# Three phase seams of an RWKV and attention stack on one Trainium2 core: the next phase's first loads, norm, splits and first group done in the phase before

## The chip, the cores and the metric

The kernel runs on one core of a Trainium2 chip. The metric is device time in microseconds (us) of one execution; before the change the median of three runs is 2033.02 us (2028.38 to 2036.36).

## The reference, cut to what matters

Inputs are `x` (8 batches x 256 rows x 512 channels), a context `ctx` of the same shape and two masks, all float32. Two layers follow each other:

```
# layer 0: RWKV block
xa  = LN(x, ln1);  sx = shift(xa, state[1]) - xa
xw, xk, xv, xr, xg = five mixes of xa and sx (tanh of a small product)
r, k, v = xr@Wr.T, xk@Wk.T, xv@Wv.T;  g = silu(xg@Wg.T);  w = exp(-exp(...))
out_l = r_l . (faaaa * k_l v_l^T + s);  s = k_l v_l^T + w_l * s     # scan over 256 rows
x = x + (groupnorm(out) * g) @ Wo.T                                # "time mix"
xc = LN(x, ln2);  sxc = shift(xc, state[0]) - xc
x = x + sigmoid((xc + sxc*fmaa_r) @ fWr.T) * (relu((xc + sxc*fmaa_k) @ fWk.T)**2 @ fWv.T)   # "channel mix"
# layer 1
x = x + self_attention(LN(x)) @ w_ao;  x = x + cross_attention(LN(x), ctx) @ w_co
x = x + gelu(LN(x) @ w1 + b1) @ w2                                 # MLP, 2048 hidden channels
```

## The kernel before

Four phases run one after another over the same 8 batches, with `x` going through HBM between them: `time_mix`, `channel_mix`, `attentions` (self attention, then cross attention) and `mlp`. Each phase opens a block with a program written out by hand for each engine: SP (SyncE) issues nearly all loads, ACT (ScalarE), DVE (VectorE), POOL (GpSimd) and PE (TensorE) compute, and semaphores order them. What stands first in an engine's program runs first; an engine that waits holds up all that is written behind the wait. Between two phases `end_phase` clears the semaphores and all engines meet at a barrier.

In `time_mix` (lines 261 to 1105) one step handles one batch in 8 units of half a head group. A unit is a 1 MB tile (`tm_unit`) into which SP loads v rows from HBM, each row broadcast to 16 partitions (`load_unit`, L434); there are four such tiles (`RING`), so unit u+4 is loaded once PE has summed unit u. POOL multiplies it by k (`unit_kv`, L707) and writes its first column (L710), DVE runs four scans over it (`unit_scan`, L599) and multiplies it by r (`unit_read`, L606), and PE sums it (`unit_part`, L982). Between the units the engines do the rest of the previous batch's output: ACT takes a square root and places the result (`place_rstd`, L810), PE spreads it (`spread_rstd`, L1007), DVE multiplies by it (`norm_apply`, L616, ahead of the reads of units 3 and 4) and gates (L622). In the last step there is no next batch, so the work of that next batch is missing; `finish` does the last batch's output. "Read 3" below is the DVE multiplication of unit 3 in the last step.

In `channel_mix` (from L1108) `first()` loads batch 0 and the three weights, DVE normalises the batch (L154 to L195), PE turns it (L207), ACT scales it (L218), and each product runs as three float32r products of high and low parts (`split_product`, L256 to L258). The parts come from `SplitWeights`: SP loads a chunk of half a weight (512 KB) into a staging tile (L242), ACT copies it to the high part (L246), DVE subtracts to get the low part (L250). The k product comes first, then the turn of the next batch, the r product and the v product.

`attentions` ends with `finish`: its last head pairs, its last output rows, and the first two of the MLP's four groups of hidden channels for batch 0 (`ff_hidden`, `ff_pre`). `mlp` then begins with the third group. For every group, DVE squares and scales (L2238, L2240), POOL multiplies (`cube`, L2306), ACT takes the tanh (L2358), DVE makes the high and low parts of the gelu (L2247, L2250, L2252) and PE does the output product (`output`). In the first batch DVE and ACT also split ten chunks between the groups: two of the second weights, two of the first weights' last quarter, and six more of the second weights. The output product of group g waits for its chunks:

```
output(n, 0)              # behind split.done 2 in the first batch
hidden(n, 3)              # behind split.done 4
output(n, 1)              # 6
ln.tensor_turn(pe, n + 1)
output(n, 2)              # 8
hidden(n + 1, 0); output(n, 3)   # 10
```

## Time and profile before

| | us |
|---|---|
| median of 3 runs (lowest, highest) | 2033.02 (2028.38, 2036.36) |
| the profiled execution, its own time | 2025.65 |
| its span in the profile | 2023.9 |
| PE busy | 1851.8 (91%) |
| DVE busy | 1584.7 (78%) |
| ACT busy | 970.2 (48%) |
| POOL busy | 490.5 (24%) |
| mean granted PE clock | 0.965 |

The profile is of one execution. Busy time is the time in which an engine runs instructions; a row of the timeline gives start, duration, engine, line, instruction, what it writes and reads, and in brackets how long the engine sat idle before it and what ended that. The phases end, as seen by the first instruction of the next one, at about 691.6 (time mix), 868 (channel mix) and 1636 us (attentions).

### The profile page before, as it was taken

To read this page: it belongs to the slowest core of one execution; us is meant where nothing else is said; L and a number is where in the kernel's file an instruction comes from. 1 tells how busy PE (TensorE), PEld (TensorE's weight loads), DVE (VectorE), ACT (ScalarE), POOL (GpSimd) and SP (SyncE) were. 2 spreads that over 40 slices of the span, in tenths; PEclk is the share of its full clock that TensorE was granted. 3 is DMA by queue.
4 is the path that set the end of the run, shared out by engine and by line. 5 is a ranking of instruction groups with operands and counts; after the bars stand their busy time and mean duration, and the time that the engine had idled before them with its cause. 6 is when DMAs were issued, how large, how long until landed. Compare 5 with 4: busy or idle time off the path is not lost. (4 is left out here: it accounts for less than half of the span.)

```text
span 2023.9 us, 34384 instructions
## 1 busy us (share of the span) xinstructions
PE 1851.8 (91%) x12938; PEld 1486.4 (73%) x12938; DVE 1584.7 (78%) x2713; ACT 970.2 (48%) x2376; POOL 490.5 (24%) x238
## 2 busy tenths in 40 slices
PE   9889899999986589989999999999999878999998
PEld 7657567567653388877888887788778667988997
DVE  4899999999999377657787778778878676666664
ACT  2323323323321254557777778777777732323221
POOL 0354554544545000010010011111111032333221
PEclk9989999999997899989999999999999888999999
DMA  5455555555553323310110113111112230000000
GB/s 199 111 125 137 141 137 142 140 135 133 147 126 113 121 83 112 115 59 12 43 53 33 53 48 110 48 48 48 48 59 79 84 120 22 21 22 22 22 22 21
DMA packets 65397, 167.65 MB, mean 83 GB/s; under 512 B 9552, under 2 KB 20688, under 8 KB 56400
## 3 DMA queue, kind: packets, MB, share of 16 engines
q1 hardware_dynamic: 60880, 157.06, 26.7%
q10 hardware_dynamic: 4352, 8.39, 1.2%
q8 instruction: 103, 1.69, 0.4%
q14 instruction: 62, 0.51, 0.1%
HBM read 140.27 MB, written 25.17 MB: 82 GB/s over the span
## 5 line engine op out<-in xcount | busy, mean ns | idle before, releaser
L707 POOL TENSOR_TENSOR tm_unit<-tm_unit,tm_kT 128x2040 f32<-128x2040 f32 x64 | 266.5, 4165 | 354.8 <-DVE tm_unit L606 215.2
L1826 ACT ACTIVATE at_prob<-at_low,at_low_min 128x256 f32<-128x256 f32 x512 | 253.6, 497 | 167.6 <-DVE at_low_min L1638 162.8
L599 DVE TENSOR_TENSOR_SCAN tm_unit<-tm_wide,tm_unit 128x512 f32<-128x512 f32 x256 | 291.7, 1201 | 0.3
L256 PE MATMUL shared_banks<-shared_lnT_hi,shared_w_hi 128*128 128x256 f32 x896 | 259.0, 289 | 5.0 <-ACTq L2363 2.7
L1630 DVE TENSOR_TENSOR at_low<-shared_banks,at_mask_neg 128x512 f32<-128x512 f32 x256 | 164.6, 685 | 125.4 <-PE shared_banks L1965 108.8
L258 PE MATMUL shared_banks<-shared_lnT_hi,shared_w_lo 128*128 128x256 f32 x896 | 254.0, 284 | 0.0
L257 PE MATMUL shared_banks<-shared_lnT_lo,shared_w_hi 128*128 128x256 f32 x896 | 254.0, 284 | 0.0
L1638 DVE CUSTOM_DVE_ANT_0 at_low<-at_low,at_mask_add 128x256 f32<-128x256 f32 x512 | 208.4, 462 | 0.0
L1762 POOL TENSOR_TENSOR at_res<-at_res,at_bo 128x1024 f32<-128x1024 f32 x16 | 39.1, 2441 | 630.4 <-DMA at_res<-x_stage 630.4
L256 PEld LDWEIGHTS shared_banks<-shared_lnT_hi,shared_w_hi 128*128 128x128 f32 x896 | 172.1, 192 | 12.9 <-issue 3.1
L257 PEld LDWEIGHTS shared_banks<-shared_lnT_lo,shared_w_hi 128*128 128x128 f32 x896 | 172.3, 192 | 1.0
L258 PEld LDWEIGHTS shared_banks<-shared_lnT_hi,shared_w_lo 128*128 128x128 f32 x896 | 172.2, 192 | 0.0
L606 DVE TENSOR_TENSOR tm_unit<-tm_unit,tm_rT 128x2048 f32<-128x2048 f32 x64 | 150.6, 2353 | 0.1
L1975 PE MATMUL shared_banks<-shared_fixed,at_prob 128*128 128x128 f32 x1024 | 135.8, 276 | 10.4 <-ACT at_probT L1834 10.4
L2306 POOL TENSOR_TENSOR ff_gel<-ff_gel,shared_stage 128x1024 f32<-128x1024 f32 x32 | 80.5, 2516 | 262.6 <-DVE ff_gel L2240 262.6
L1834 ACT ACTIVATE at_probT<-shared_banks 128x512 f32<-128x512 f32 x256 | 136.2, 584 | 2.5 <-PE shared_banks L1975 2.5
L1975 PEld LDWEIGHTS shared_banks<-shared_fixed,at_prob 128*128 128x128 f32 x1024 | 119.1, 143 | 20.4 <-issue 11.6
L982 PE MATMUL tm_ps<-tm_unit,tm_pick 128*32 128x256 f32 x1024 | 76.4, 417 | 55.4 <-DVE tm_unit L606 55.3
L256 PE MATMUL shared_banks<-ff_w_hi,ff_hid_hi 128*128 128x512 f32 x256 | 105.0, 410 | 17.1 <-DVE ff_w_lo L250 9.3
L257 PE MATMUL shared_banks<-ff_w_lo,ff_hid_hi 128*128 128x512 f32 x256 | 104.0, 406 | 0.0
L258 PE MATMUL shared_banks<-ff_w_hi,ff_hid_lo 128*128 128x512 f32 x256 | 103.4, 404 | 0.0
L2358 ACT ACTIVATE ff_gel<-ff_gel 128x1024 f32<-128x1024 f32 x32 | 33.9, 1060 | 141.7 <-POOL ff_gel L2306 141.7
(247 smaller groups left out, 4429.1 us busy)
## 6 DMA issues: line engine op xcount, KB each, us to landing
tm_unit<-v_rows SPq DMA_DIRECT2D x64, 1024.0 KB
at_x<-x_stage SPq DMA_DIRECT2D x16, 512.0 KB, 4.5
at_res<-x_stage SPq DMA_DIRECT2D x16, 512.0 KB
x_stage<-at_res SPq DMA_DIRECT2D x16, 512.0 KB
shared_stage<-in_w SPq DMA_DIRECT2D x12, 512.0 KB, 4.5
cm_x<-x_stage SPq DMA_DIRECT2D x9, 512.0 KB, 5.5
tm_x<-in_x SPq DMA_DIRECT2D x8, 512.0 KB, 16.1
tm_res<-in_x SPq DMA_DIRECT2D x8, 512.0 KB, 11.7
```

The lines of the kernel that those rows point to most:

```text
L256: pe.matmul(out, a[0], b[0], start=start, stop=False)
L257: pe.matmul(out, a[0], b[1], start=False, stop=False)
L258: return pe.matmul(out, a[1], b[0], start=False, stop=stop)
L599: r = dve.tensor_tensor_scan(buf[:, i, :], decays, buf[:, i, :], 0.0, ALU.mult, ALU.add)
L606: dve.tensor_tensor(buf[:, :, :], buf[:, :, :], rT[par][:, c, :].unsqueeze(1).broadcast_to([P, UW, L]), ALU.mult)\
L707: pool.tensor_tensor(buf[:, :, 1:L], buf[:, :, 1:L], kT[par][:, c, 1:L].unsqueeze(1).broadcast_to([P, UW, L - 1]), ALU.mult)\
L1630: dve.tensor_tensor(low[h % LIVE][:, :, :], ps_score[h % 2][:, :, :], mask_neg[m][:, :, :], ALU.mult)\
L1638: r = dve.tensor_tensor_reduce(low[h % LIVE][:, t, :], low[h % LIVE][:, t, :], mask_add[m][:, t, :], 1.0, 3.0e38, ALU.add, ALU.min, low_mi ...
L1826: r = act.activation(prob[h % LIVE][:, t, :], low[h % LIVE][:, t, :], ACT.Exp, bias=low_min[h % LIVE][:, t:t + 1], scale=-1.0, accum_out=r ...
L1834: act.activation(probT[h % TURNED][:, :, :], ps_turn[h % 2][:, :, :], ACT.Copy).then_inc(probT_done.sem, 1)
L1975: r = pe.transpose(ps_turn[h % 2][:, k, t * P:(t + 1) * P], prob[h % LIVE][:, t, k * P:(k + 1) * P], ident)
L2306: pool.tensor_tensor(gel[g % 2][:, :, :], gel[g % 2][:, :, :], pre[g % 2][:, :, :], ALU.mult)\
```

## The change

At the seam from time mix to channel mix, a `Bridge` of SBUF tiles outlives the time mix. Time mix's tiles for the v, k and r weights, two of its three mixed tiles and one k tile lie there, and the parts of the channel mix's k and r weights and its normalised batch 0 are laid over them. In the time mix's last step SP loads the four chunks of fWk and fWr into tiles that are free by then, behind the load of unit 5 and ahead of those of units 6 and 7; ACT copies the high parts behind `g_out` (chunks 0 and 1, ahead of `place_rstd`) and behind the widening for unit 4 (chunks 2 and 3); DVE subtracts the low parts in `finish`. In the same step batch 0 of the channel mix (loaded in step 5) gets its moments on DVE (at units 1 and 4), is normalised on ACT, turned on PE and scaled on ACT into the k tile. `channel_mix` starts at the mix of batch 0 and splits only fWv. At the seam from attentions to MLP, a `Tail` keeps the attention's q, k and source tiles: ACT and DVE split the first two chunks of the second weights over q and k in the attention's `finish`, all of group 0's gelu is done there, two more chunks are staged for the MLP, and the MLP's first batch starts with group 1 and splits eight chunks instead of ten.

```diff
@@ time_mix, SP
+                rows = x_in[n, :, :] if n < B else x_out[0, :, :]
+                sp.dma_start(x[par][:, :, :], rows.rearrange("(t p) c -> p t c", p=P)).then_inc(x_loaded.sem, 16)
+
+            def load_next(chunk, free):
+                sp.wait_ge(free.sem, free.all(B - 1))
+                sp.sem_inc(passed.sem, 1)
+                split.sync_load(sp, chunk)
...
                 load_unit(n, par, RING + 1)
-                if third_next:
+                if n + 3 <= B:
                     load_x(n + 3, 1 - par)
+                if n + 3 == B:
+                    for tile, name in ((bridge.vecs, "chan_vecs"), (bridge.prev, "prev0")):
+                        sp.dma_start(tile[:, :, :], weights[name]).then_inc(next_in.sem, 16)
+                if not next_batch:
+                    load_next(0, mix_scaled)
+                    load_next(1, now_ps)
+                    load_next(2, ln.normed_done)
+                    load_next(3, proj_ps)
                 for u in range(RING + 2, UNITS):
                     load_unit(n, par, u)
@@ time_mix, DVE
+                    if not next_batch:
+                        if u == 1:
+                            ln.vector_moments(dve, B, 0, with_eps=False)
+                        if u == 4:
+                            norm_input(B)
...
             def finish(n):
+                for i in range(4):
+                    split.vector_lo(dve, i)
                 norm_rstd(n)
@@ time_mix, ACT
+            def next_turned_out(part):
+
+                act.wait_ge(next_in.sem, 32)
+                act.wait_ge(kv_done.sem, kv_done.all(B - 2))
+                act.wait_ge(rkf_done.sem, rkf_done.all(B - 2))
+                ln.scalar_out(act, B, part, before=None if part else (bridge.kT, bridge.prev, 0),
+                              scale=bridge.vecs[:, 0, :], shift=bridge.vecs[:, 1, :],
+                              out=lambda c: bridge.kT[:, c, 1:L + 1])
+
+            def next_weights(chunks):
+                act.wait_ge(proj_ps.sem, proj_ps.all(B - 1))
+                for i in chunks:
+                    split.scalar_hi(act, i)
...
+                if not next_batch:
+                    ln.scalar_std(act, B, eps[:, 0:1])
                 g_out(n, par)
+                if not next_batch:
+                    next_weights((0, 1))
                 if prev_batch:
                     place_rstd(n - 1)
                 if next_batch:
                     v_out(n + 1, 1 - par)
                 widen(n, par, 2)
+                if not next_batch:
+                    next_weights((2, 3))
@@ time_mix, PE
-                    if second_next and u == 6:
-                        ln.tensor_turn(pe, n + 2, 0)
+                    if (second_next or not next_batch) and u == 6:
+                        ln.tensor_turn(pe, n + 2 if next_batch else B, 0)
@@ channel_mix, SP
-                for i in range(6):
+                credit(sp, [x_loaded])
+                for i in range(2):
                     split.sync_load(sp, i)
@@ channel_mix, DVE
             def first():
-                norm(0, 0)
-                for i in range(2):
-                    split.vector_lo(dve, i)
                 mix(0)
                 mixed_lo(0, "k", k_ps)
                 mixed_lo(0, "r", r_ps)
-                for i in range(2, 6):
+                for i in range(2):
                     split.vector_lo(dve, i)
@@ attentions, DVE
             def finish(n):
                 invert_sums(n, n % 2)
+                for i in (14, 15):
+                    resplit.vector_lo(dve, i)
                 normalise(n)
                 mixed_low(n, 1)
+                ff_square()
                 for t in range(TT):
                     residual(n, t)
+                ff_gelu()
@@ attentions, ACT
                 for h in range(NH - 4, NH):
                     prob_copy(n, h)
+                    if h % 2:
+                        next_weights(n, (14 + (h - NH + 4) // 2,), score_ps)
                 for g in (2, 3):
                     raw_copy(n, g)
                 mixed_high(n, 1)
-                for g in range(2):
-                    ff_pre(g)
+                ff_pre(0)
+                act.wait_ge(ff_cube_done.sem, 1)
+                act.activation(tail.src[:, :, :], tail.src[:, :, :], ACT.Tanh, scale=0.7978845608028654)\
+                   .then_inc(ff_tanh_done.sem, 1)
+                ff_pre(1)
@@ mlp, DVE
             def first():
-                square(0, 0)
-                for i in range(2):
+                square(0, 1)
+                for i in range(4):
                     split.vector_lo(dve, i)
 
             def step(n, par, first=False):
-                gelu(n, 0)
-                square(n, 1)
-                if first:
-                    for i in range(2, 4):
-                        split.vector_lo(dve, i)
+                if not first:
+                    gelu(n, 0)
+                    square(n, 1)
                 gelu(n, 1)
@@ mlp, PE
                 hidden(n, 2)
+                output(n, 0)
                 if first:
                     pe.wait_ge(split.done.sem, 2)
-                output(n, 0)
+                hidden(n, 3)
                 if first:
                     pe.wait_ge(split.done.sem, 4)
-                hidden(n, 3)
-                if first:
-                    pe.wait_ge(split.done.sem, 6)
                 output(n, 1)
```

The first place is ACT in the last step of the time mix; `tm_gT` and `tm_g_half` are the gate (L783 and L784 before), `tm_rstd_quarters` is `place_rstd`, `tm_wide` is the widened decay that the scans of units 4 and 5 read. Before:

```order
L798 ACTIVATE tm_head_rstd<-tm_ps_turn,tm_eps 128x64
L783 ACT_TABLE_LOAD
L783 ACTIVATE tm_gT<-tm_ps 128x1024
L784 ACTIVATE tm_g_half<-tm_ps 128x1024
L810 ACTIVATE tm_rstd_quarters<-tm_head_rstd 32x64 x4
L776 ACTIVATE tm_wide<-tm_decay_e 128x2x255
L822 ACTIVATE tm_y_sb<-tm_y_sb,tm_vecs 128x256 x4
```

And with the change:

```order
L850 ACTIVATE tm_gT<-tm_ps 128x1024
L851 ACTIVATE tm_g_half<-tm_ps 128x1024
L283 ACTIVATE bridge_w_part<-tm_shift 128x1024
L283 ACTIVATE bridge_w_part<-tm_rkf 128x1024
L877 ACTIVATE tm_rstd_quarters<-tm_head_rstd 32x64 x4
L843 ACTIVATE tm_wide<-tm_decay_e 128x2x255
L283 ACTIVATE bridge_w_part<-tm_x 128x1024
L283 ACTIVATE bridge_w_part<-tm_mixed 128x1024
L889 ACTIVATE tm_y_sb<-tm_y_sb,tm_vecs 128x256 x4
```

The copies of chunks 0 and 1 now stand between the gate and `place_rstd`, those of chunks 2 and 3 between the widening and the scaling.

The second place is SP in the same step, with the change; the four chunk loads stand behind the load of unit 5 (the row ahead of them) and ahead of units 6 and 7, and the 5 loads in the first row are units 0 to 4:

```order
L486 DMA tm_unit<-v_rows 128x1x2048 x5
L492 DMA tm_res<-in_x 128x2x512
L486 DMA tm_unit<-v_rows 128x1x2048
L279 DMA tm_shift<-in_fWk 128x1024
L279 DMA tm_rkf<-in_fWk 128x1024
L279 DMA tm_x<-in_fWr 128x1024
L279 DMA tm_mixed<-in_fWr 128x1024
L486 DMA tm_unit<-v_rows 128x1x2048 x2
```

Before, units 5 to 7 followed each other with nothing between them.

The third place is DVE at the start of the MLP, up to the gelu of group 2, with the change (`ff_gel` is group 1, `tail_src` group 2):

```order
L2346 MEMSET ff_half 128x2
L2367 TENSOR_TENSOR ff_gel<-shared_stage 128x1024
L2369 TENSOR_SCALAR ff_gel<-ff_gel 128x1024
L287 TENSOR_TENSOR shared_w_lo<-shared_stage,shared_w_hi 128x1024 x2
L287 TENSOR_TENSOR ff_w_lo<-ff_stage,ff_w_hi 128x1024 x2
L2376 SCALAR_TENSOR_TENSOR ff_hid_hi<-ff_gel,shared_stage 128x1024
L2379 SCALAR_TENSOR_TENSOR ff_gel<-ff_gel,shared_stage 128x1024
L2381 TENSOR_TENSOR ff_hid_lo<-ff_gel,ff_hid_hi 128x1024
L2367 TENSOR_TENSOR tail_src<-shared_stage 128x1024
L2369 TENSOR_SCALAR tail_src<-tail_src 128x1024
L287 TENSOR_TENSOR ff_w_lo<-shared_stage,ff_w_hi 128x1024 x2
```

Before, a square, a pair of low parts and a whole gelu of group 0 stood ahead of the square of group 1; now the square of group 1 comes first, and both of the first pairs of low parts follow it.

## Rows read from the trace of the kernel before

**Rows 1.** The page, busy time of each engine, its share, instructions.
```profile
PE 1851.8 (91%) x12938; PEld 1486.4 (73%) x12938; DVE 1584.7 (78%) x2713; ACT 970.2 (48%) x2376; POOL 490.5 (24%) x238
```
**Rows 2.** Windows: stretch, length, busy (instructions) by engine, PE clock, DMA share, GB/s.
```profile
576.00:590.00 14.00, 11.20 (x53) 6.85 (x51) 13.97 (x11) 1.44 (x2) 5.72 (x3) 1.00 0.44 106
615.00:620.00 5.00, 4.25 (x61) 2.72 (x59) 5.00 (x5) 2.15 (x3) 3.19 (x2) 1.00 0.84 154
```
**Rows 3.** Timeline of DVE, last step: read 3, scans 4 and 5, read 7.
```profile
625.83 5.05 DVE L606 TENSOR_TENSOR tm_unit<-tm_unit,tm_rT 128x2048 f32<-128x2048 f32 x1
631.02 4.57 DVE L599 TENSOR_TENSOR_SCAN tm_unit<-tm_wide,tm_unit 128x512 f32<-128x512 f32 x4
639.32 4.57 DVE L599 TENSOR_TENSOR_SCAN tm_unit<-tm_wide,tm_unit 128x512 f32<-128x512 f32 x4
...
659.69 2.29 DVE L606 TENSOR_TENSOR tm_unit<-tm_unit,tm_rT 128x2048 f32<-128x2048 f32 x1
```
**Rows 4.** Timeline of ACT, last step: second part of the gate, place_rstd.
```profile
620.37 1.02 ACT L784 ACTIVATE tm_g_half<-tm_ps 128x1024 f32<-128x1024 f32 x1
621.27 1.03 ACT L810 ACTIVATE tm_rstd_quarters<-tm_head_rstd 32x64 f32<-32x64 f32 x4
```
**Rows 5.** Timeline of POOL and SP, last step: units 4 and 5, residual, load of unit 5.
```profile
624.92 3.81 POOL L707 TENSOR_TENSOR tm_unit<-tm_unit,tm_kT 128x2040 f32<-128x2040 f32 x1 [6.73 <-DMA tm_unit<-v_rows]
633.21 3.81 POOL L707 TENSOR_TENSOR tm_unit<-tm_unit,tm_kT 128x2040 f32<-128x2040 f32 x1 [2.28 <-DMA tm_unit<-v_rows]
614.40 0.39 SPq L440 DMA_DIRECT2D tm_res<-in_x  x1
618.68 0.59 SPq L434 DMA_DIRECT2D tm_unit<-v_rows  x1
```
**Rows 6.** DMA issues of 612 to 628 us, and of the page: count, KB, us to landing.
```profile
tm_res<-in_x SPq DMA_DIRECT2D x1, 512.0 KB, 11.9
...
shared_stage<-in_w SPq DMA_DIRECT2D x12, 512.0 KB, 4.5
```
**Rows 7.** Timeline of PE, last step: the spreading for norm_apply of units 3 and 4.
```profile
622.36 1.13 PE L1007 MATMUL tm_ps_turn<-tm_rstd_quarters,tm_head_out 128*128 128x256 f32 x4 [0.36 <-ACT tm_rstd_quarters L810]
633.81 1.59 PE L1007 MATMUL tm_ps_turn<-tm_rstd_quarters,tm_head_out 128*128 128x256 f32 x4
```
**Rows 8.** Timeline, the channel mix's start: DVE and PE.
```profile
691.63 0.06 DVE L1218 MEMSET cm_half<- 128x2 f32 x1 [14.12 <-PEq L65]
704.10 1.22 DVE L1229 TENSOR_TENSOR cm_shift<-cm_xc 128x1024 f32<-128x1024 f32 x1 [1.85 <-ACT cm_xc L218]
709.85 0.55 PE L256 MATMUL shared_banks<-cm_xk_hi,cm_wk_hi 128*128 128x256 f32 x1 [7.85 <-issue]
719.16 0.34 PE L207 MATMUL shared_banks<-shared_fixed,cm_ln_normed 128*128 128x128 f32 x1 [1.74 <-DVE cm_ln_normed L195]
```
**Rows 9.** Timeline of DVE and PE, the MLP's first batch.
```profile
1636.96 1.23 DVE L2238 TENSOR_TENSOR ff_gel<-shared_stage 128x1024 f32<-128x1024 f32 x1 [0.95 <-DVEq L73]
1638.83 4.56 DVE L250 TENSOR_TENSOR ff_w_lo<-shared_stage,ff_w_hi 128x1024 fp32r<-128x1024 f32 x2
1649.11 1.22 DVE L2238 TENSOR_TENSOR ff_gel<-shared_stage 128x1024 f32<-128x1024 f32 x1
1656.84 2.02 ACT L246 ACTIVATE ff_w_hi<-shared_stage 128x1024 fp32r<-128x1024 f32 x2
1673.73 1.22 DVE L2252 TENSOR_TENSOR ff_hid_lo<-ff_gel,ff_hid_hi 128x1024 fp32r<-128x1024 f32 x1
1681.29 0.80 PE L256 MATMUL shared_banks<-ff_w_hi,ff_hid_hi 128*128 128x512 f32 x1 [7.35 <-DVE ff_w_lo L250]
1700.77 1.22 DVE L2258 SCALAR_TENSOR_TENSOR ff_x<-shared_banks,ff_x 128x1024 f32<-128x1024 f32 x1 [2.04 <-PE shared_banks L258]
```
**Rows 10.** Timeline of DVE and ACT, the attention's tail.
```profile
1629.70 0.69 DVE L1685 TENSOR_TENSOR at_res<-at_res,shared_banks 128x512 f32<-128x512 f32 x1 [2.11 <-PE shared_banks L258]
1634.01 0.84 ACT L1911 ACTIVATE shared_stage<-shared_banks,shared_ff_b 128x256 f32<-128x256 f32 x2 [2.04 <-PE shared_banks L258]
```

More of the change, by code:

```diff
@@ L876, in step @@
                         turned_out(n + 2, part)
+                if not next_batch:
+                    for part in range(2):
+                        next_turned_out(part)
                 if next_batch:
@@ L2103, in _, with mlp @@
             over_two_layers(start, step, finish)
-def mlp(nc, held, x_in, x_out, weights, shared):
+def mlp(nc, held, x_in, x_out, weights, shared, tail):
     GROUPS = FF // C
@@ L2284, in step @@
                 gelu(n, 3)
-                if first:
-                    for i in range(8, 10):
-                        split.vector_lo(dve, i)
                 square(n + 1, 0)
@@ L2376, in step @@
                 tanhs(n, GROUPS - 1)
-                if first:
-                    for i in (8, 9):
-                        split.scalar_hi(act, i)
                 pre_copy(n + 1, 0)
```

231 lines of the change are left out of this document (147 added, 84 removed).

## The prediction

> **What bounds the kernel.** I read the page first: PE is busy 91% of the span [rows 1], so time can come only from stretches where PE waits, and the seams between phases are such stretches. The timelines of the two changed seams come next, then, since the first seam buys its gain with work moved into the time mix, the timeline and the DMA rows of that phase's last step.
>
> The channel mix opens at 691.63, and PE's first product starts at 709.85 [rows 8]; ahead of it stand the load, norm, turn, scaling and split. The first turn after that product waits 1.74 us more for DVE. In the MLP's first batch DVE is the pace: the output product of group 2 starts at 1681.29 after 7.35 us of waiting for low parts, although the gelu it needs was done at 1673.73 + 1.22 = 1674.95 [rows 9]. The end of that batch, at 1700.77, is followed by 323 us in which PE waits 1.1 us in all, so what is won before it is kept.
>
> In the last step of the time mix DVE sets the end: read 7 ends at 659.69 + 2.29 = 661.98 [rows 3]. It is paced by unit loads: POOL waits 6.73 us for unit 4 and 2.28 us for unit 5, which land at 624.92 and 633.21 [rows 5].
>
> **The channel mix's start, 13.1 us off.** From the shift to PE's first product the path is 709.85 - 704.10 = 5.75 us [rows 8], and it stays: shift, mix, high, low. The mix can now start as soon as DVE has counted its semaphores up; the MLP shows 0.95 us for that behind its own memset [rows 9]. So PE starts at 691.63 + 0.06 + 0.95 + 5.75 = 698.4 instead of 709.85: 11.4 us. DVE reaches the next norm earlier against PE too, by the first norm and two pairs of low parts that are gone, so the 1.74 us go: 13.1. No more: the gaps of the later turns recur in every second batch and belong to the loop.
>
> **The MLP's first batch, 14.0 us off.** Before, DVE takes from 1636.96 to 1649.11 for the square, a pair of low parts and the gelu of group 0, and from there 25.84 us to the end of the gelu of group 2 [rows 9]. Now the second part starts at 1636.96 and has one more pair in it, 4.56 us at the row's price (with POOL working beside it). The gelu of group 2 ends at 1636.96 + 25.84 + 4.56 = 1667.4, and its chunks (4 and 5) are split before the norm, so nothing else holds the output product of group 2: 1681.29 - 1667.4 = 13.9, say 14.0. PE is then through output(0,0), hidden(0,3), output(0,1) and the turn, all of which it can do earlier, as group 0's parts and second weights lie ready; it waits some 5 us again ahead of output(0,2), and I leave that product's own length and all behind it as they were (19.4 us to 1700.77): the low parts of the next norm are due at about 1675, inside it.
>
> **The attention's tail, at nothing.** DVE gets two subtractions, a square and three gelu instructions, ACT two copies and a tanh, POOL one product. The subtractions stand in DVE's wait for the inverse; the square stands ahead of a wait for PE; the gelu comes behind the last residual, which ends at 1629.70 + 0.69 = 1630.39 [rows 10], and costs 3 x 1.23 and gaps, to 1634.2, while ACT's last bias copies run to 1634.01 + 0.84 = 1634.85. The cover is 0.7 us; if it goes, each microsecond above it costs one. SP's two more loads are behind the residual load and ahead of the store, which waits for DVE anyway.
>
> **The time mix's last step, 12.0 us on.** This is the price of the first gain. SP issues the four chunks right behind unit 5 (618.68 [rows 5]), so at about 619.3 to 621. The like of them is the residual load, 512 KB on the same queue, issued at 614.40 behind unit 4: it took 11.9 us [rows 6] and landed at 626.3, that is 1.4 us after unit 4. Where no unit is ahead, such a load lands in 4.5 us [rows 6]. So a load queued behind a unit waits for it. Unit 5 lands at 633.21 and each chunk 1.4 us later: chunk 1 at 636.0. The chunks' packets on idle DMA engines slow the unit in flight; that isn't shown alone, so it lies between nothing and 3 us (in 615 to 620, when half of the residual load ran beside unit 4, the engines' share was 0.84 and they moved 154 GB/s [rows 2]); I take 1.0, near the lower end, since the unit is half through: 637.0.
>
> ACT reaches the copy of chunk 0 at 620.37 + 1.02 = 621.4 [rows 4] and is held to 638.1 (637.0 plus the second copy). Behind it stands `place_rstd`, which ran at 621.27 before. It takes 1.03 us [rows 4], PE's spreading 1.6 [rows 7], norm_apply 0.6: DVE begins read 3 at about 641.4 and ends it at 643.7, where it ended at 625.83 + 5.05 = 630.88 [rows 3], 12.8 later. From there the rest took 31.1 us to 661.98, 0.8 of it a read slowed beside POOL (scans 4 and 5 start 8.3 us apart [rows 3]); DVE no longer waits for units, so I take 30.3. Sum: 12.8 - 0.8 = 12.0 us. The other additions hide: the two statistics and their sums on DVE (1.5 us) lie in this wait, unit 6 falls back by the four chunks (4 x 1.4 = 5.6 us) and is needed about 11 us later than before, the turns on PE lie in its waits for reads, and the four subtractions of `finish` (4.9 us) fit between read 7 and the reciprocal, 5.6 us before. The x load of step 5 is one as in the steps before it.
>
> **Sum.** 13.1 + 14.0 - 12.0 = 15.1 us. The profiled execution's own time is 2025.65, so it would be 2010.5; the median of the runs lies 7.4 above that execution, and against it the forecast is 2033.0 - 15.1 = 2017.9 us.
>
> **Rivals.**
>
> *A, the chunks land early.* They take the 4.5 us of rows 6, ACT copies them by 626, and `place_rstd` is 5 us late where DVE had a wait for unit 4. For it: nothing but that row; against it: the 11.9 us. What is left is the delay of units 6 and 7, about 2.5 us in place of 12.0: 2033.0 - 24.6 = 2008.4. The Trainium skill, page DMA: Bandwidth & Descriptors, section Bandwidth, has a load of 1 MB at 6.15 us; by it a unit issued at 618.68 would be in by 625 and the outcome would be near this rival's. The trace disagrees for these loads: unit 5 landed 14.5 us after its issue [rows 5].
>
> *B, the MLP stays late.* ACT splits chunks 4 and 5 ahead of the tanh of group 2. They are issued at about 1643.4 as before, and all that the trace says of their landing is that the copy at 1656.84 did not wait [rows 9]. If they land only then, pair, norm and gelu move by up to 5 us: gain 10.1, 2022.9. Against it: 4.5 us is the usual landing.
>
> *C, slower than before.* The place is ACT's hold in the last step. If the packets of all four chunks mix with unit 5 and all move at the slowest rate I find for units (106 GB/s [rows 2]), 1.05 + 4 x 0.52 MB behind 624.92 take 29.7 us, and chunk 1 lands at 654.6, not 637.0. The price is 29.6 instead of 12.0 and the time 2033.0 + 2.5 = 2035.5. It decides from a landing at 652. Against it: the residual load came 1.4 us behind its unit.
>
> **Chances.** Half a per cent, 10.2 us, is about what a measurement of this kernel can tell from no change. The forecast has 0.62 (its terms, with 0 to 3 us of slowing, 2 us on the MLP and 2 on the rest, put three quarters of that beyond 0.5% faster), A 0.18, B 0.15, C 0.05. Faster by over 0.5%: 0.68; within: 0.28; slower: 0.04. The range takes A's 2008.4 and B with the slowing: 2007 to 2025.
>
> **What would show it.** In the last step: ACT idle some 13 to 15 us ahead of its first chunk copy, released by the DMA of a chunk; DVE idle about as long ahead of norm_apply; read 7 ending some 12 us later; POOL's waits for DMA gone behind unit 5. In the channel mix: first product 6.8 us behind the memset. In the MLP: output(0,0) right behind the first group, output(0,2) some 31 us after the phase's memset where it was 45. Wrong would be: ACT's chunk copies at 624 (A), a wait of ACT for DMA in the MLP (B), or a copy of chunk 1 after 650 (C).

## The result

The changed kernel takes 2020.91 us (median of 20 runs, 2015.58 to 2040.12) against 2031.45 us (20 runs, 2024.06 to 2044.74): ratio 0.9948, 95% interval 0.9933 to 0.9964. That is 10.5 us less (7.3 to 13.6), where 15.1 were forecast, and 2020.9 us, where 2017.9 was, inside the range of 2007 to 2025. Half a per cent is 10.2 us: the gain is 0.52%, and its interval, 0.36% to 0.67%, takes in the bound that I set for "faster", so on which side of it the change lies is not settled. The forecast was made on the median of three runs, 2033.02; the median of 20 is 1.6 us lower. That is luck on my side: the time is 3.0 us off the forecast, the gain 4.6. The profiled execution has 2024.48 us of its own, a span of 2021.0, so the two profiles differ by less (2.9 us in span) than the medians do; no term below is read from the difference of the spans.

Busy times of the changed kernel (compare [rows 1]):

```profile
PE 1853.4 (92%) x12938; PEld 1486.9 (74%) x12938; DVE 1576.2 (78%) x2712; ACT 973.2 (48%) x2379; POOL 484.7 (24%) x237
```

**The time mix's last step**, timeline of ACT (answers to [rows 4]; `bridge_w_part<-tm_shift` is the copy of chunk 0):

```profile
620.40 1.02 ACT L851 ACTIVATE tm_g_half<-tm_ps 128x1024 f32<-128x1024 f32 x1
641.00 1.06 ACT L283 ACTIVATE bridge_w_part<-tm_shift 128x1024 fp32r<-128x1024 f32 x1 [19.58 <-DMA tm_shift<-in_fWk]
642.20 1.06 ACT L283 ACTIVATE bridge_w_part<-tm_rkf 128x1024 fp32r<-128x1024 f32 x1
643.16 1.03 ACT L877 ACTIVATE tm_rstd_quarters<-tm_head_rstd 32x64 f32<-32x64 f32 x4
```

DVE, POOL and SP in the same step (answer to [rows 3, 5]): norm_apply, read 3 and read 7; units 4 and 5; the loads of unit 5 and of chunk 0:

```profile
646.36 0.69 DVE L676 TENSOR_TENSOR tm_y_sb<-tm_y_sb,tm_ps_turn 128x512 f32<-128x512 f32 x1 [18.74 <-PE tm_ps_turn L1099]
646.96 2.28 DVE L666 TENSOR_TENSOR tm_unit<-tm_unit,tm_rT 128x2048 f32<-128x2048 f32 x1
...
677.43 2.29 DVE L666 TENSOR_TENSOR tm_unit<-tm_unit,tm_rT 128x2048 f32<-128x2048 f32 x1
```

```profile
629.24 3.81 POOL L774 TENSOR_TENSOR tm_unit<-tm_unit,tm_kT 128x2040 f32<-128x2040 f32 x1 [6.28 <-DMA tm_unit<-v_rows]
649.39 3.81 POOL L774 TENSOR_TENSOR tm_unit<-tm_unit,tm_kT 128x2040 f32<-128x2040 f32 x1 [16.20 <-DVE tm_unit L666]
```

```profile
618.53 0.59 SPq L486 DMA_DIRECT2D tm_unit<-v_rows  x1
619.24 0.38 SPq L279 DMA_DIRECT2D tm_shift<-in_fWk  x1
```

The hold is there, at the place that was forecast: ACT waits 19.58 us for chunk 0, `place_rstd` runs at 643.16, DVE waits 18.74 us for what follows from it, and POOL, which waited for units before, now waits for DVE. Read 7 ends at 679.72, 17.7 us later than in the profile of before. By the DMA view chunk 0 landed 21.7 us after its issue and chunk 1 22.4 us after its own, so at 640.9 and 642.1.

**The channel mix's start** (answers to [rows 8]): DVE's memset and shift, then PE's first product and its first three turns:

```profile
709.41 0.06 DVE L1307 MEMSET cm_half<- 128x2 f32 x1 [14.16 <-PEq L65]
710.62 1.23 DVE L1318 TENSOR_TENSOR cm_shift<-bridge_kT 128x1024 f32<-128x1024 f32 x1 [1.15 <-issue]
```

```profile
716.33 0.58 PE L293 MATMUL shared_banks<-cm_xk_hi,bridge_w_part 128*128 128x256 f32 x1 [12.17 <-DVE cm_xk_lo L1331]
723.90 1.03 PE L244 MATMUL shared_banks<-bridge_fixed,cm_ln_normed 128*128 128x128 f32 x8
745.03 1.97 PE L244 MATMUL shared_banks<-bridge_fixed,cm_ln_normed 128*128 128x128 f32 x8 [3.23 <-DVE cm_ln_normed L232]
766.28 1.10 PE L244 MATMUL shared_banks<-bridge_fixed,cm_ln_normed 128*128 128x128 f32 x8 [0.51 <-DVE cm_ln_normed L232]
```

The product starts 6.92 us behind the memset (18.22 before) and the first turn waits for nothing. But the second turn now waits 3.23 us, where it waited 1.44 before, and runs at half speed: the windows ahead of that wait and behind it (the number behind POOL's is PE's granted clock) read

```profile
736.00:742.00 6.00, 5.79 (x49) 5.59 (x47) 5.36 (x6) 1.59 (x3) 0.00 (x0) 1.00 0.01 3
745.00:750.00 5.00, 4.97 (x16) 4.30 (x17) 2.13 (x2) 2.16 (x6) 0.00 (x0) 0.50 0.89 305
```

**The MLP's first batch and the attention's tail** (answers to [rows 9, 10]): the last residual and the end of the gelu, ACT's last bias copies; the MLP's memset, its first square, the low parts for group 2's gelu, the end of the batch; PE's output product of group 2:

```profile
1641.43 0.69 DVE L1774 TENSOR_TENSOR at_res<-at_res,shared_banks 128x512 f32<-128x512 f32 x1 [2.11 <-PE shared_banks L295]
...
1644.55 1.23 DVE L1841 TENSOR_TENSOR tail_src_lo<-tail_src,tail_src_hi 128x1024 fp32r<-128x1024 f32 x1
1647.73 0.06 DVE L2346 MEMSET ff_half<- 128x2 f32 x1 [1.96 <-PEq L65]
1649.20 1.23 DVE L2367 TENSOR_TENSOR ff_gel<-shared_stage 128x1024 f32<-128x1024 f32 x1 [1.41 <-DVEq L2350]
...
1678.17 1.23 DVE L2381 TENSOR_TENSOR tail_src_lo<-tail_src,tail_src_hi 128x1024 fp32r<-128x1024 f32 x1
...
1698.55 1.23 DVE L2387 SCALAR_TENSOR_TENSOR ff_x<-shared_banks,ff_x 128x1024 f32<-128x1024 f32 x1 [2.04 <-PE shared_banks L295]
```

```profile
1645.72 0.84 ACT L2028 ACTIVATE shared_stage<-shared_banks,shared_ff_b 128x256 f32<-128x256 f32 x2 [2.04 <-PE shared_banks L295]
...
1659.73 1.06 ACT L283 ACTIVATE ff_w_hi<-shared_stage 128x1024 fp32r<-128x1024 f32 x1 [2.20 <-DMA shared_stage<-in_w]
```

```profile
1679.54 0.76 PE L293 MATMUL shared_banks<-ff_w_hi,tail_src_hi 128*128 128x512 f32 x1 [4.67 <-DVE tail_src_lo L2381]
```

From the memset to the batch's end it is 1698.55 - 1647.73 = 50.82 us, and 1700.77 - 1635.95 = 64.82 before: 14.0 us, as forecast. Group 2's product starts 31.8 us behind the memset (31 forecast, 45.3 before) and waits 4.67 (5 forecast); output(0,0) starts at 1655.77, right behind the first group. In the tail, DVE's last row ends at 1645.78, ahead of ACT's at 1646.56: the cover of 0.7 us held. The memset comes 5.6 us behind the end of the last residual, as before.

### The profile page after: what moved, and what is told of

It reads as the page before. It is cut to its first block and busy times, and to the rows that moved or that the text cites. A ratio compares the mean times of both kernels' runs of the same rounds, so it can differ in the third digit from the quotient of the medians.

```text
span 2021.0 us, 34409 instructions
## 1 busy us (share of the span) xinstructions
PE 1853.4 (92%) x12938; PEld 1486.9 (74%) x12938; DVE 1576.2 (78%) x2712; ACT 973.2 (48%) x2379; POOL 484.7 (24%) x237
## 5 line engine op out<-in xcount | busy, mean ns | idle before, releaser
L1943 ACT ACTIVATE at_prob<-at_low,at_low_min 128x256 f32<-128x256 f32 x512 | 253.6, 497 | 169.0 <-DVE at_low_min L1727 164.0
L1719 DVE TENSOR_TENSOR at_low<-shared_banks,at_mask_neg 128x512 f32<-128x512 f32 x256 | 164.6, 684 | 127.6 <-PE shared_banks L2088 111.0
L1727 DVE CUSTOM_DVE_ANT_0 at_low<-at_low,at_mask_add 128x256 f32<-128x256 f32 x512 | 204.0, 453 | 0.0
L774 POOL TENSOR_TENSOR tm_unit<-tm_unit,bridge_kT 128x2040 f32<-128x2040 f32 x32 | 133.4, 4169 | 214.9 <-DVE tm_unit L666 128.4
L293 PEld LDWEIGHTS shared_banks<-shared_lnT_hi,shared_w_hi 128*128 128x128 f32 x896 | 172.8, 193 | 13.4 <-issue 3.1
L774 POOL TENSOR_TENSOR tm_unit<-tm_unit,tm_kT 128x2040 f32<-128x2040 f32 x32 | 133.3, 4166 | 161.5 <-DVE tm_unit L666 94.4
L1022 PE MATMUL tm_ps<-bridge_mixed,bridge_w 128*128 128x256 f32 x736 | 164.1, 381 | 5.5 <-ACT tm_g_half L851 4.6
L1022 PEld LDWEIGHTS tm_ps<-bridge_mixed,bridge_w 128*128 128x128 f32 x736 | 138.5, 190 | 29.3 <-issue 11.1
L1943 ACT ACTIVATION_READ_ACCUMULATOR at_prob<-at_low,at_low_min 128x1 f32 x512 | 95.9, 187 | 0.0
L1074 PEld LDWEIGHTS tm_ps<-tm_unit,tm_pick 128*32 128x32 f32 x1024 | 29.2, 115 | 84.8 <-DVE tm_unit L666 54.7
```

The source lines that it names most:

```text
L293: pe.matmul(out, a[0], b[0], start=start, stop=False)
L774: pool.tensor_tensor(buf[:, :, 1:L], buf[:, :, 1:L], kT[par][:, c, 1:L].unsqueeze(1).broadcast_to([P, UW, L - 1]), ALU.mult)\
L1022: r = pe.matmul(ps_proj[:, m, :], w_proj[f][:, c, m * P:(m + 1) * P], mixed[SLOT[j]][:, c, :], start=c == 0, stop=c == CT - 1)
L1719: dve.tensor_tensor(low[h % LIVE][:, :, :], ps_score[h % 2][:, :, :], mask_neg[m][:, :, :], ALU.mult)\
L1727: r = dve.tensor_tensor_reduce(low[h % LIVE][:, t, :], low[h % LIVE][:, t, :], mask_add[m][:, t, :], 1.0, 3.0e38, ALU.add, ALU.min, low_mi ...
L1943: r = act.activation(prob[h % LIVE][:, t, :], low[h % LIVE][:, t, :], ACT.Exp, bias=low_min[h % LIVE][:, t:t + 1], scale=-1.0, accum_out=r ...
```

## The experiments

Ten more kernels ran, and the kernel before once more, in three sets. Since executions scatter, each kernel's profile is read by stretches, worked out from the DVE rows of its timeline: the last step of the time mix from the end of read 0 to the end of read 7, the channel mix from memset to memset, and the MLP's first batch from memset to the back end.

| kernel | ratio to before (95%) | last step | channel mix | MLP first batch |
|---|---|---|---|---|
| before | 1 | 55.0 | 177.4 | 64.8 |
| before_again | one run | 61.1 | 178.7 | 64.7 |
| mlp_seam_only | 0.9934 (0.9912 to 0.9956) | 59.2 | 178.4 | 50.9 |
| bridge_only | 1.0013 (0.9991 to 1.0035) | 71.6 | 169.3 | 64.8 |
| the change | 0.9948 (0.9933 to 0.9964) | 73.1 | 169.9 | 50.8 |
| copies_late | 0.9928 (0.9900 to 0.9956) | 70.4 | 169.4 | 51.3 |
| half_ahead | 0.9927 (0.9903 to 0.9951) | 68.7 | 168.8 | 51.3 |
| hold_behind | 0.9978 (0.9956 to 1.0000) | 70.4 | 166.5 | 51.2 |
| loads_behind | 0.9899 (0.9864 to 0.9935) | 60.4 | 169.7 | 51.2 |
| warm_turn | 0.9928 (0.9902 to 0.9953) | 65.6 | 169.0 | 51.3 |
| low_parts_later | 0.9915 (0.9887 to 0.9944) | 64.6 | 166.3 | 51.2 |
| units_first | 0.9886 (0.9848 to 0.9925) | 53.6 | 165.7 | 51.1 |
| units_first_warm | 0.9905 (0.9870 to 0.9939) | 61.1 | 164.6 | 50.9 |

The MLP's and the channel mix's lengths repeat within 1.5 us between kernels that have the same code there, with one exception: hold_behind's channel mix is that of loads_behind and takes 166.5 us, 2.3 to 3.4 less than the others with that code (on the turns, below). The last step does not repeat so well. Its six microseconds of scatter in the kernel before (55.0, 59.2, 61.1) are as large as most effects in it, so that column settles only the large ones. The attentions took 763.4 to 771.2 us with no order by kernel, and read 0 of the last step ended at 606.6 and 613.2 with the change and without it at 607.0, 610.9 and 614.0: nothing is lost ahead of that step.

### The two seams apart

mlp_seam_only has the time mix and channel mix of before, bridge_only the attentions and MLP of before.

> The kernel before with the seam from attentions to MLP alone changed (time mix and channel mix as before). My term for it is 14.0 us: 2017.5 on a median of 2031.5, ratio 0.993. The first MLP batch's end then comes 50.8 us after that phase's memset, as in the changed kernel's trace (before: 64.8). The rival, that the two added copies, subtractions and the gelu lengthen the attention's tail, would leave 12 us or less.

> The kernel before with the seam from time mix to channel mix alone changed. From the spans of the two traces it is 17.8 us dearer in the time mix and 7.5 us cheaper in the channel mix, so 10 us slower than before (2041); from the medians (10.5 us gained in all, 14.0 of it by the other seam) it is only 3 to 4 us slower (2035). The forecast had 1.1 us faster. In its channel mix I expect the second turn to wait 3.2 us again, 20.95 us behind the end of the first k product, and to see whether TensorE's granted clock falls behind that wait as in the changed kernel's trace (0.50 in 745 to 750) or only in that execution.

The MLP seam by itself gains 0.66%, 13.4 us of 2030 (8.9 to 17.9). That agrees with the term; the interval alone would also admit the rival's 12 or less, and it is the rows of the tail above, with its cover of 0.7 us, that speak against a loss there. The bridge by itself gains nothing that can be seen: 2.6 us slower, between 1.8 faster and 7.1 slower. That interval holds the forecast's 1.1 us faster too; what went wrong is read from the profiles. Its channel mix is 169.3 us against 177.4, 178.4 and 178.7, so 8 to 9 us are won there, and its last step is 71.6 us. With the change's own 73.1, the two kernels with this step average 72.4, the three without it 58.4: 13.9 us before rounding. The two lengths together make the bridge some 5 us slower. The second turn waited 3.23 us again and the clock fell to 0.50 again, so that is no accident of one execution:

```profile
751.13 1.97 PE L244 MATMUL shared_banks<-bridge_fixed,cm_ln_normed 128*128 128x128 f32 x8 [3.23 <-DVE cm_ln_normed L232]
771.19 1.10 PE L244 MATMUL shared_banks<-bridge_fixed,cm_ln_normed 128*128 128x128 f32 x8 [0.50 <-DVE cm_ln_normed L232]
```

### What the last step pays for

copies_late takes the hold away and leaves the loads where they are:

```diff
                 g_out(n, par)
-                if not next_batch:
-                    next_weights((0, 1))
...
                 widen(n, par, 2)
-                if not next_batch:
-                    next_weights((2, 3))
...
                     for part in range(2):
                         next_turned_out(part)
+                    next_weights((0, 1, 2, 3))
```

> The changed kernel with ACT's four copies of the next weights' chunks moved behind the scaling of the turned next batch; the chunk loads stay between unit 5 and units 6 and 7. In the changed kernel read 7 ends at 679.7 (before: 662.0). Theory 1 (ACT's hold behind the chunks is the whole price): place_rstd is back at 621 to 622, read 3 ends when it did before (631) or 4 us later with its unit, read 7 ends at 663 to 666, and the time is 14 to 17 us under the changed kernel, about 2005. Theory 2 (the chunks' bytes ahead of units 6 and 7 cost by themselves): the engines that carry the units are busy with the other half of the chunks until about 644.5, so unit 6 lands at 652 and unit 7 at 660, POOL waits for both, read 7 ends near 672, and the gain over the changed kernel is only 7 to 9 us, about 2013. I expect theory 2's number, with the hold gone all the same.

The hold is gone, but the step is hardly shorter: 70.4 us against 73.1 and 71.6. POOL's rows for units 4 to 7 show what took its place:

```profile
629.78 5.01 POOL L774 TENSOR_TENSOR tm_unit<-tm_unit,tm_kT 128x2040 f32<-128x2040 f32 x1 [6.10 <-DMA tm_unit<-v_rows]
640.98 5.33 POOL L774 TENSOR_TENSOR tm_unit<-tm_unit,tm_kT 128x2040 f32<-128x2040 f32 x1 [6.05 <-DMA tm_unit<-v_rows]
654.73 4.51 POOL L774 TENSOR_TENSOR tm_unit<-tm_unit,tm_kT 128x2040 f32<-128x2040 f32 x1 [8.28 <-DMA tm_unit<-v_rows]
662.85 4.51 POOL L774 TENSOR_TENSOR tm_unit<-tm_unit,tm_kT 128x2040 f32<-128x2040 f32 x1 [3.48 <-DMA tm_unit<-v_rows]
```

Every unit is waited for, and unit 6 comes 13.8 us behind unit 5. Theory 2 stands; its number (read 7 near 672) was too kind by 5 us, theory 1's (663 to 666) wrong by 12. So the late units alone cost nearly what hold and late units do together. In the times copies_late is 4 us faster than the change (0.9928 against 0.9948), with intervals that overlap, where 7 to 9 were expected.

loads_behind moves the four loads behind the load of unit 7 in SP's program; half_ahead moves chunks 2 and 3 only. Both have the late copies.

```diff
-                if not next_batch:
-                    load_next(0, mix_scaled)
-                    load_next(1, now_ps)
-                    load_next(2, ln.normed_done)
-                    load_next(3, proj_ps)
                 for u in range(RING + 2, UNITS):
                     load_unit(n, par, u)
+                if not next_batch:
+                    load_next(0, mix_scaled)
+                    load_next(1, now_ps)
+                    load_next(2, ln.normed_done)
+                    load_next(3, proj_ps)
```

> As copies_late, and the four chunk loads are issued behind the load of unit 7 instead of behind unit 5. Theory 1: no further gain over copies_late. Theory 2: the units land as before the change (unit 5 at 633, unit 7 at 645), the chunks after them by 656, read 7 ends at 662 to 664, and the time is 16 to 18 us under the changed kernel: 2003 to 2005, 27 to 29 us under the kernel before.

> Copies late as in copies_late, but only chunks 0 and 1 are loaded ahead of units 6 and 7, chunks 2 and 3 behind unit 7. From the end of read 0 to the end of read 7 of the last step copies_late took 70.4 us and loads_behind 60.4 (the kernel before 55.0, and 59.2 in mlp_seam_only). If the chunks' bytes ahead of the units are the price, half of them cost half: about 65 us, unit 6 about 10 to 11 us behind unit 5 instead of 13.8. If the price is a wait for something else (SP's order, the stage tiles), it stays near 70 or drops to 60 at once.

The last step of loads_behind took 60.4 us, and 65.6 and 64.6 in the two later kernels with the same time mix: 63.5 on average, 7 to 10 us less than with the loads ahead. The kernel's ratio, 0.9899, is 20.5 us less than before (13.2 to 27.6), where 27 to 29 were expected. One reason is that unit 6 was late even so, 10.8 us behind unit 5:

```profile
643.28 3.81 POOL L774 TENSOR_TENSOR tm_unit<-tm_unit,tm_kT 128x2040 f32<-128x2040 f32 x1 [2.45 <-DMA tm_unit<-v_rows]
654.12 4.49 POOL L774 TENSOR_TENSOR tm_unit<-tm_unit,tm_kT 128x2040 f32<-128x2040 f32 x1 [6.89 <-DMA tm_unit<-v_rows]
```

half_ahead is inconclusive: unit 6 came 11.1 us behind unit 5, as expected, but unit 5 itself 12.1 behind unit 4, the step took 68.7 us instead of 65, and its time does not differ from copies_late.

hold_behind shows the hold with the units nearly on time (unit 6 came 9.3 us behind unit 5): loads behind unit 7, the four copies right behind the widening for units 4 and 5.

```diff
                 widen(n, par, 2)
                 if not next_batch:
-                    next_weights((2, 3))
+                    next_weights((0, 1, 2, 3))
```

> Loads behind unit 7 as in loads_behind, but all four copies right behind the widening for units 4 and 5, where ACT must hold until the chunks are in, about 10 us after unit 7. Here the hold stands by itself, with the units on time. Theory: ACT is held until about 656 to 660 in the clock of that trace's last step, the widening for units 6 and 7 and the turned batch come that late, scan 6 waits for it, and the last step from read 0 to read 7 takes 66 to 72 us instead of 60.4. Rival (a hold costs nothing as long as DVE has other units to read): 60 to 62.

```profile
660.57 1.06 ACT L283 ACTIVATE bridge_w_part<-tm_shift 128x1024 fp32r<-128x1024 f32 x1 [25.03 <-DMA tm_shift<-in_fWk]
667.30 1.23 DVE L682 TENSOR_TENSOR tm_yg<-tm_y_sb,tm_gT 128x1024 f32<-128x1024 f32 x1 [13.04 <-ACT tm_y_sb L889]
```

ACT was held for 25.03 us, DVE waited 13.04 us for the scaling that ACT does behind the copies (not for the widening, as expected), and the step took 70.4 us, 7 more than the average of 63.5. One step of 70.4 would not be clear of the scatter, but the times are: 0.9978 (0.9956 to 1.0000) touches none of the intervals of the three kernels with the same loads and late copies (0.9899, 0.9928, 0.9915), although its channel mix was shorter than that of the first two. So a hold does cost when the units are nearly on time: the rival falls. This hold is longer than the change's (25.03 against 19.58 us) and stands at another place, so it gives no price for the change's.

### Units and chunks in flight together

Why were the units late? The windows of loads_behind, first with a unit alone in flight, then with chunks beside it, then a unit alone again, then the chunks' rest alone (the last two numbers are the share of the 16 DMA engines and GB/s):

```profile
636.00:644.00 8.00, 3.17 (x19) 1.72 (x20) 7.86 (x6) 0.60 (x1) 5.55 (x3) 0.66 0.50 142
646.00:657.00 11.00, 1.94 (x16) 0.60 (x16) 11.00 (x8) 4.09 (x7) 4.11 (x3) 0.63 1.00 170
658.00:661.00 3.00, 0.00 (x0) 0.00 (x0) 3.00 (x2) 0.00 (x0) 1.75 (x2) 0.50 0.51 162
662.00:667.00 5.00, 5.00 (x25) 2.80 (x26) 5.00 (x5) 0.92 (x3) 4.96 (x2) 0.61 0.41 162
```

A unit keeps half of the DMA engines busy. Chunks beside it fill the other half, share 1.00, yet the sum rises only from 142 or 162 to 170 GB/s: in this profile most of what the chunks move, the unit loses. In the change the same stretch lies at 622 to 633, then a unit alone, then the chunks' rest, for which ACT was waiting:

```profile
622.00:633.00 11.00, 1.94 (x16) 0.59 (x16) 5.47 (x5) 0.00 (x0) 4.72 (x3) 0.50 0.97 176
634.00:639.00 5.00, 0.00 (x0) 0.00 (x0) 0.00 (x0) 0.00 (x0) 0.00 (x0) 0.50 0.50 125
640.00:644.00 4.00, 0.00 (x0) 0.00 (x0) 0.00 (x0) 2.82 (x6) 0.00 (x0) 0.50 0.52 213
```

The rates scatter: in low_parts_later unit and chunks moved 161 GB/s together, in copies_late 179, and in units_first units without chunks 176 in 628 to 643 and as much as 199 in 636 to 643, at a share of 0.51. In hold_behind, whose chunks were issued from 643.7 on and came in beside unit 6, the rate was higher:

```profile
640.00:650.00 10.00, 4.95 (x26) 2.59 (x30) 9.82 (x10) 0.00 (x0) 4.94 (x3) 0.67 0.78 201
```

So 170 GB/s is no fixed limit, and a single shared rate is not shown. What does hold is the landing of unit 6 behind unit 5, wherever POOL waited for that load: 7.6, 8.1 and 8.4 us without chunks in flight (mlp_seam_only, units_first_warm, before_again), and 9.3 to 13.8 with them (hold_behind 9.3, loads_behind 10.8, half_ahead 11.1, warm_turn 12.3, low_parts_later 12.4, copies_late 13.8). In four of these six the chunks are issued behind unit 7, so it is not their place ahead of unit 6 in SP's program that delays it.

units_first tests this further: SP waits for unit 7 to have landed and only then loads the chunks. It also has the edit of low_parts_later (next section).

```diff
+                    last = unit_loaded[(UNITS - 1) % RING]
+                    sp.wait_ge(last.sem, last.at(n, 16 * ((UNITS - 1) // RING + 1)))
+                    sp.sem_inc(passed.sem, 1)
                     load_next(0, mix_scaled)
```

> On top of low_parts_later: SP holds the four chunk loads until unit 7 has landed, so that no chunk packet moves beside a unit. In loads_behind they moved beside unit 6, which landed 10.8 us behind unit 5 (12.4 in low_parts_later; 7.6 in mlp_seam_only), with the engines' share at 1.00 and 170 GB/s against 0.50 and 142 GB/s for a unit alone. Theory 1 (units and chunks share one bandwidth of about 170 GB/s): unit 6 lands 8 us behind unit 5, read 0 to read 7 takes 55 to 60 us (64.6 in low_parts_later), the chunks land within 10 us behind unit 7 and their copies are done about when read 7 ends, and the time is 3 to 5 us under low_parts_later, ratio near 0.989. Theory 2 (the last step's length varies for other reasons): no change. If the chunks land later than about 5 us behind read 7, the reciprocal waits for them and the gain is gone.

```profile
628.57 3.81 POOL L777 TENSOR_TENSOR tm_unit<-tm_unit,tm_kT 128x2040 f32<-128x2040 f32 x1 [3.91 <-DMA tm_unit<-v_rows]
636.36 3.81 POOL L777 TENSOR_TENSOR tm_unit<-tm_unit,tm_kT 128x2040 f32<-128x2040 f32 x1 [1.72 <-DMA tm_unit<-v_rows]
643.13 4.50 POOL L777 TENSOR_TENSOR tm_unit<-tm_unit,tm_kT 128x2040 f32<-128x2040 f32 x1 [2.82 <-DVE tm_unit L669]
651.07 4.51 POOL L777 TENSOR_TENSOR tm_unit<-tm_unit,tm_kT 128x2040 f32<-128x2040 f32 x1 [2.29 <-DVE tm_unit L669]
```

Units 4 and 5 come 7.8 us apart and POOL waits for DVE at units 6 and 7, no longer for a load. In units_first_warm, with the same loads, POOL waited for all of units 4 to 7, as in before_again, but unit 6 came 8.1 us behind unit 5. The chunks were issued at 646.65 to 648.11, and ACT's first copy at 660.88 did not wait. The last step took 53.6 us, and 61.1 in units_first_warm: on average 57.4, the level of the kernel before (58.4). The time is 2009.19 us, ratio 0.9886 (0.9848 to 0.9925), 23 us less than before, the best of all and better than the change, whose interval it does not touch. Against low_parts_later (0.9915) and loads_behind (0.9899) the intervals overlap, so the 3 to 5 us expected are not shown in the times; in the profiles the average of the last step fell from 63.5 to 57.4, about the size of its scatter.

### The channel mix's turns

low_parts_later makes DVE do a chunk's low part behind the next batch's norm instead of ahead of it:

```diff
                 norm(n + 1, (n + 1) % 2)
+                if n:
+                    split.vector_lo(dve, 1 + n)
                 kk_lo(n)
...
                 else:
                     next_lo()
-                split.vector_lo(dve, 2 + n)
+                    split.vector_lo(dve, 2 + n)
                 back(n, n % 2)
```

> On top of loads_behind: in the channel mix DVE makes the low part of each next-phase chunk behind the norm of the next batch instead of ahead of the output and that norm. Theory 1 (DVE's and ACT's chain from the end of a k product to the turn after the next one sets the pace; from the traces it is about 19.5 us, so two gaps in a row always sum to 1.5 us, and 3.2 us for the first two, with 1.74 + 1.44 before and 0 + 3.23 now): a 1.1 us shorter chain takes 1.1 us off every second gap, the 3.23 us become 2.1, and the channel mix takes 4 to 5 us less (169.7 to 165), or 7 to 8 less if TensorE's granted clock then no longer falls behind the wait. Theory 2 (each turn waits for its own loads or for something else on DVE): the gaps stay and the time with them.

```profile
743.41 1.12 PE L244 MATMUL shared_banks<-bridge_fixed,cm_ln_normed 128*128 128x128 f32 x8 [2.09 <-DVE cm_ln_normed L232]
763.42 1.09 PE L244 MATMUL shared_banks<-bridge_fixed,cm_ln_normed 128*128 128x128 f32 x8 [0.50 <-DVE cm_ln_normed L232]
```

The second turn waits 2.09 us instead of 3.23, by the 1.14 of one subtraction, and the channel mix takes 166.3 us instead of 169.7, 3.4 less where 4 to 5 were expected: later gaps went from 0.50 and 1.05 in turn to 0.50 each, not to the 0.4 per pair of my sum. Of the 3.4 us, 1.2 come from the clock, whose fall cost less here (below). Theory 1 is shown in its kind, that DVE's and ACT's chain sets those turns. The rule is seen without any edit too: before_again's first two turns waited 1.22 and 1.99, before's 1.74 and 1.44, and both pairs sum to 3.2, as do the change's 0 and 3.23. The third profile with that code is an exception: in mlp_seam_only the waits were 2.09 and 0.43, 2.5 in sum; there the clock fell behind the first of them, and the second turn came 21.9 us behind the end of the first k product instead of 20.9 or 21.0.

> The kernel before once more, for a second profile of its time mix. Read 0 to read 7 of the last step took 55.0 us in its profile and 59.2 in mlp_seam_only, whose time mix is the same. If executions scatter, it comes out between 54 and 60, and the profile of before was at the short end; if 55.0 is what the kernel before always does, it is 55.0 again.

It came out at 61.1, just past the end of what was expected; 55.0 is the short end.

warm_turn puts 24 matmuls whose results are overwritten into the 3.23 us, units_first_warm 9 into 2.09:

```diff
                 r.then_inc(k_ps.sem, 1)
+                if n == 1:
+                    ln.turned_free(pe, n + 1, 0)
+                    for _ in range(24):
+                        pe.matmul(ps_turn[:, 0, 0:P], fixed[:, 0, :], fixed[:, 0, :], start=True, stop=True)
                 ln.tensor_turn(pe, n + 1)
```

> On top of loads_behind: 24 extra matmuls of 128x128 (their results are overwritten) fill PE's 3.23 us of idle time ahead of the second turn of the channel mix. If the idle time is what makes the granted clock fall to 0.50 for 5 us behind it, the clock stays at 1.00, the turn takes 1.1 instead of 1.97 us, the r product behind it 5.7 instead of 7.7, and the channel mix is 2.5 to 3 us shorter (169.7 to 167). If the fall has another reason, it stays and the channel mix is as long as in loads_behind or longer by what the extra matmuls overhang (under 1 us).

```profile
749.98 1.04 PE L244 MATMUL shared_banks<-bridge_fixed,cm_ln_normed 128*128 128x128 f32 x8
768.37 1.09 PE L244 MATMUL shared_banks<-bridge_fixed,cm_ln_normed 128*128 128x128 f32 x8 [0.49 <-DVE cm_ln_normed L232]
```

> units_first with 9 extra matmuls of 128x128 in PE's 2.09 us of idle time ahead of the second turn of the channel mix (24 of them took 5.3 us in warm_turn, 0.22 each, so 9 take 2.0). If the idle time is what lets the clock fall, it stays at 1.00 and the channel mix takes 1.5 to 2.8 us less than in units_first (166.3 to 164); if not, it is the same.

In both the clock stayed at 1.00. In warm_turn the second turn to the third is 18.4 us, against 21.2 in loads_behind: the fall cost 2.8 us there, and as much in the change (745.03 to 766.28). In bridge_only, copies_late, half_ahead, low_parts_later and units_first the same distance is 19.9 to 20.1 us, so there it cost only 1.4 to 1.6: the clock came back sooner. hold_behind needed no matmuls: its clock stayed at 1.00 behind a wait of 3.09 us, the distance is 18.45, and that is most of why its channel mix is shorter. The 24 matmuls overhang by 2.0 us, more than the 1 us I had allowed, and so the channel mix is only 0.7 us shorter. The 9 fit, the distance is 18.5 us against 20.1 in units_first, and the channel mix is 164.6 us against 165.7: 1.1 less, where 1.5 to 2.8 were expected. That is too little to see in the times of whole kernels.

## Why the prediction was right, and where it was off

- **The MLP's first batch, -14.0.** Right in size (14.0 in the profiles, 13.4 by the kernel that has this seam alone) and in its working: 31.8 us from the memset to output(0,2). One sign I had named against it, a wait of ACT for DMA in the MLP, did appear (the longest 2.20 us, at 1659.73), and cost nothing, as DVE took up that low part only at 1665.55. Rival B asked for the wrong mark.
- **The attention's tail, 0.** Right, with the cover of 0.7 us in place.
- **The channel mix's start, -13.1: this step failed.** Its first part, 11.4, was 11.3 in the profiles. The 1.74 us of the first turn were counted as won "against PE". They were not: that wait comes from a chain on DVE and ACT that starts at the end of the first k product, and the second turn stands 20.94 us behind that end before (717.42 to 738.36) and 20.97 now (724.06 to 745.03). What isn't waited at the first turn is waited at the second. And behind the doubled wait the granted clock fell, which cost 2.8 us in the change and 1.6 in bridge_only. Counted from the memset, on average over the change and bridge_only against the three profiles without the bridge, the first turn comes 13.1 us earlier (14.8 against 27.9), just as forecast, but the second 11.6, the third 9.4 and the end of the phase 8.6 (169.6 against 178.2). So the term is about -8.6: "so the 1.74 us go: 13.1" is where the step fails, as it took what the first turn gains for what the phase gains.
- **The last step, +12.0.** The mechanism and the place were right; the size is 13.9 by the averages and was 17.7 between the two profiles, of which some is scatter. It is partly luck that 13.9 lies so near to 12.0, as both parts of my sum were too small and they have opposite signs: from the end of read 0 to that of read 3 the step grew by 16.8 us (41.9 against 25.1 on average), where I had 12.8, and from there to the end of read 7 it shrank by 2.9 (30.4, as I had 30.3, against 33.3), where I had 0.8, having only the profile with 31.1 before me. The landing of the chunks was the mis-sized part of the first. Chunk 1 was forecast in at 637.0 and came at 642.1. Unit 3 was already 2.7 us late ahead of any chunk (POOL's rows 616.95 against 614.24), and the slowing of units in flight, taken as 1.0 out of 0 to 3, was more: unit 4 landed 12.3 us behind unit 3 (10.7 before), and in copies_late, where POOL's rows show it, unit 5 came 11.2 behind unit 4 (8.3 before), 4.5 us in all against that one profile; the kernels with no chunks in flight there had 7.9 to 11.1 and 7.8 to 10.0 for these two distances, so part of the 4.5 is scatter. I had thought of the chunks' packets as moving on idle engines at little cost to the unit; in the change the two together moved 176 GB/s at a share of 0.97, and a unit alone, right behind that, 125 at 0.50.
- **What the prediction got right for too narrow a reason.** It put the price on the hold alone, and delay of units 6 and 7 at nothing, as they were needed later. copies_late shows that without the hold the units would have cost nearly the same, 70.4 us. Rival A's second half, that with no hold only 2.5 us are left, falls with it: 12.0 are left over the average of 58.4. And the 14.5 us that rival A sets against a quick unit 5 count from its issue; for 6.2 of them unit 4 was still in flight.
- **Sum.** -8.6 - 14.0 + 13.9 = -8.7 us from the profiles, against -10.5 (7.3 to 13.6 less) measured; forecast -15.1. The difference of 6.4 between profiles and forecast is the channel mix's 4.5 us and 1.9 in the last step.

Left open: what limits a unit with chunks beside it (chunks alone reached 213 GB/s, and 745 to 750 us of the change 305 at a share of 0.89, so it is no limit of the DMA engines at large), and what makes the last step scatter by six microseconds with one and the same program. Rival C's late landing did not occur: where the chunks were loaded behind unit 5, chunk 1 came 22.4 us after its issue (the change), 23.0 (copies_late), 23.8 (half_ahead) and 21.0 (bridge_only), where C needed some 32.

## What to carry to other kernels

Work moved ahead over a seam is only won if the phase before has the resource free, and here a good part of that resource was the rate of the loads in flight, which a compute engine's idle time does not show: look at the GB/s of the stretch and at when the other loads land, not only at the share of DMA engines, before calling a transfer hidden. When two delays lie beside each other, removing one of them (here the hold) may show little; take both away. A wait that goes from one turn of a pipelined loop isn't won until the chain behind the wait is shorter: measure from where that chain starts.

## What the runs showed of the hardware

- Twice as many busy DMA engines moved little more, or no more, in most windows. Units alone moved 125 (the change) to 199 GB/s (units_first) at a share of about 0.50, units and chunks 161 to 179 at about 1.00, but 201 at 0.78 in hold_behind. The Trainium skill, page DMA: Bandwidth & Descriptors, section Why a DMA increments its semaphore by 16 and not by 1, says that a transfer spreads over the largest number of engines up to 16 that divides the outermost dimensions of both sides. The unit's source has 8 rows outermost, and the share of 0.50 agrees with 8 engines.
- The granted clock fell to 0.50, the lower level (1.2 GHz), behind waits of PE of 3.23 to 3.25 us in five kernels and of 2.09 us in three, and did not behind waits of 1.99 (before_again) and, once, of 3.09 (hold_behind). The length of the wait alone does not tell which it will be, nor what it costs: 2.8 us twice, 1.4 to 1.6 five times. Where matmuls filled the wait, it stayed at 1.00 both times.
